# A row-maximum subtraction on POOL, moved to the head of its step, in a gated cross-attention with top-32 selection and a mixture of experts

## What was changed

In POOL's step the subtraction, with its two waits, stands first instead of after the two rounds of `take_out`, the `rsqrt` of the first norm, and the key spreading. In steps 0 to 15 POOL therefore waits for the row maximum of its own tile (made late in the step before) and for the transposes that read the same half of `z_sb` before it takes anything out.

```diff
             def step(k, par, kk, half, units):
                 if has(kk, 0):
+                    pool.wait_ge(max_ready, k + 1)
+                    if later(kk, 0, 2):
+                        pool.wait_ge(p_mm, k - 1)
+                    nc.gpsimd.tensor_tensor(z_sb[:, par].rearrange("p j (h n) -> p (j h) n", h=2), s_sb[:, par],
+                                            row_max[:, par].unsqueeze(2).to_broadcast([P, HEADS, N]),
+                                            ALU.subtract).then_inc(z_ready, 1)
                     take_out(k, par, 0)
                     take_out(k, par, 1)
...
-                if has(kk, 0):
-                    pool.wait_ge(max_ready, k + 1)
-                    if later(kk, 0, 2):
-                        pool.wait_ge(p_mm, k - 1)
-                    nc.gpsimd.tensor_tensor(z_sb[:, par].rearrange("p j (h n) -> p (j h) n", h=2), s_sb[:, par],
-                                            row_max[:, par].unsqueeze(2).to_broadcast([P, HEADS, N]),
-                                            ALU.subtract).then_inc(z_ready, 1)
```

## What the kernel has to compute

```python
# x (8, 256, 128), context (8, 64, 128), 16 heads of 8, top 32 of 64 keys
Q = heads(layernorm(x) @ Wq.T + bq); K = heads(ctx @ Wk.T + bk); V = heads(ctx @ Wv.T + bv)
scores = einsum('bhsd,bhnd->bhsn', Q, K) / sqrt(8)
top, idx = top_k(scores, 32)
att = softmax(top) @ V[idx]                       # per head
x = x + tanh(g_xattn) * (att @ Wo.T + bo)
y = layernorm(x)
probs = softmax(y @ w_router)                     # 8 experts, top 1
e = argmax(probs); moe = probs[e] * (relu(y @ w1[e] + b1[e]) @ w2[e] + b2[e])
x = x + tanh(g_ffn) * moe
```

## Where the time went without the edit

| | before |
|---|---|
| median of 3 runs | 406.1 us (401.86, 406.1, 407.52) |
| span of the profiled execution, first to last instruction | 398.5 us |
| PE busy | 288.7 us (72%) |
| DVE busy | 267.3 us (67%) |
| POOL busy | 197.5 us (50%) |
| ACT busy | 134.0 us (34%) |
| L478 `z_sb` on POOL, 16 times | 31.1 us, 1941 ns each |
| L789 `cross` on DVE, 16 times | 25.2 us, 1574 ns each |
| chain that ended last | PE 49%, DVE 21%, issue 14%, ACT 6% |

### Its profile

One profiled execution on the slowest core, in us unless ns is written; L12 is line 12 of the kernel. 1 busy time (PEld: TensorE's weight loads), 2 busy tenths in 40 slices (PEclk: granted clock), 3 DMA queues, 4 the chain that ended last, 5 costly groups with the idle time before them and its releaser, 6 DMA issues.

```text
span 398.5 us, 6871 instructions
## 1 busy us (share of the span) xinstructions
PE 288.7 (72%) x1504; PEld 207.7 (52%) x1504; DVE 267.3 (67%) x1519; ACT 134.0 (34%) x393; POOL 197.5 (50%) x280
## 2 busy tenths in 40 slices
PE   2696656857685584747498987898978886799920
PEld 0362434444463443435265755767657674699920
DVE  0296898897998989899998946978789214002002
ACT  2304222324232232413244443353433332366610
POOL 3664758465474845648463823464637213034034
PEclk9956656566565858668577857676688685599975
DMA  6499900000000000000522322232322201899433
GB/s 138 145 291 287 291 17 1 7 1 8 1 7 0 7 7 2 7 2 7 174 100 74 88 74 74 67 86 67 88 74 86 82 0 55 282 310 346 167 92 87
DMA packets 37980, 36.85 MB, mean 92 GB/s; under 512 B 4658, under 2 KB 33332, under 8 KB 37940
## 3 DMA queue, kind: packets, MB, share of 16 engines
q1 hardware_dynamic: 33840, 33.36, 27.4%
q0 software_dynamic: 1024, 2.10, 1.8%
q10 hardware_dynamic: 3076, 0.99, 1.1%
HBM read 23.07 MB, written 13.37 MB: 91 GB/s over the span
## 4 chain that ended last, share of the span: by engine, by line
PE 49%; DVE 21%; issue 14%; ACT 6%; POOL 3%; DMA 3%; SPq 1%; DVEq 1%; POOLq 0%; ACTq 0%
PE ps_s L923 10%; DVE ranks L616 9%; PE ps_y L882 6%; PE ps_h L873 5%; PE ps_att L977 3%; PE ps_y L884 3%; PE ps_att L994 2%; PE ps_front L1012 2%; PE ps_p L962 2%; PE ps_att L995 2%; PE ps_p L882 2%; PE ps_front L866 2%; DVE top_mark L625 2%; PE ps_s L873 2%; DVE hi L807 1%
## 5 line engine op out<-in xcount | busy, mean ns | idle before, releaser
L923 PE MATMUL ps_s<-kb,q_t 128*128 128x512 f32 (+1 forms) x64 | 61.1, 1067 | 1.6 <-POOL kb L421 0.9
L616 DVE MAX8 ranks<-pairs 128x8 f32<-128x32 f32 x512 | 50.7, 176 | 4.3 <-issue 3.6
L412 POOL TENSOR_SCALAR rstd<-mv 128x1 f32<-128x1 f32 x32 | 7.4, 232 | 88.8 <-DVE mv L842 85.2
L616 DVE MAX8 ranks<-rest 128x8 f32<-128x32 f32 x512 | 50.2, 171 | 1.2 <-POOL rest L459 1.2
L456 POOL TENSOR_TENSOR rest<-top_mark,lowest 128x512 f32<-128x512 bf16 x32 | 33.3, 1040 | 30.8 <-DVE top_mark L625 30.6
L459 POOL TENSOR_TENSOR rest<-rest,pairs 128x512 f32<-128x512 f32 x32 | 41.2, 1289 | 2.5
L977 PE MATMUL ps_att<-vb,p_t 128*128 128x18 f32 (+1 forms) x256 | 33.6, 275 | 10.8 <-ACT p_t L550 10.2
L717 DVE SCALAR_TENSOR_TENSOR x_all<-x_all,share_all 128x128 f32<-128x128 f32 x16 | 5.7, 355 | 52.5 <-DMA x_all<-ys,back 52.5
L977 PEld LDWEIGHTS ps_att<-vb,p_t 128*128 128x128 f32 x256 | 32.2, 204 | 13.8 <-issue 7.8
L447 POOL DMA_INDIRECT x_all<-ys,back x16 | 15.3, 954 | 43.0 <-DMA ys<-y_all 38.7
L625 DVE SCALAR_TENSOR_TENSOR top_mark<-pairs,ranks 128x512 bf16<-128x512 f32 x32 | 31.3, 978 | 4.3 <-issue 2.5
(11 more groups left out here) (131 smaller groups left out, 592.6 us busy)
## 6 DMA issues: line engine op xcount, KB each, us to landing
w_ring<-in_w SPq DMA_DIRECT2D x30, 578.0 KB, 4.4
xs<-zeros SPq DMA_DIRECT2D x2, 4544.0 KB, 25.5
xs_ring<-xs SPq DMA_DIRECT2D x30, 64.0 KB, 3.5
ys<-y_all SPq DMA_DIRECT2D x14, 128.0 KB, 4.2
out<-x_all SPq DMA_DIRECT2D x8, 128.0 KB, 2.0
x_all<-in_x SPq DMA_DIRECT2D x1, 896.0 KB, 4.4
ctx_twice<-in_ctx ACTq DMA_DIRECT2D x1, 512.0 KB
ctx_t<-in_ctx ACTq DMA_DIRECT2D x1, 256.0 KB, 4.0
```

What stands on the lines that cost most here:

```text
L616: last = nc.vector.max(ranks[:, g, 8 * r:8 * r + 8], src[:, g, :])
L923: mm = nc.tensor.matmul(ps_s[:, heads, :], q_t[:, nxt, :], kb[:, bass.ds(next_batch, 1), heads, :].rearrange("p a h n -> p (a h n)"), star ...
```

## Timing with the edit

Change in run time: +3.3%.

The changed kernel is slower: 419.0 us median against 405.56 us, ratio 1.0334 with a 95% interval of 1.023 to 1.0439. The prediction was 402 us with a range up to 407.5. Some executions of a kernel lay over 1.5% above its fastest; the medians given here are over all of them, and the ratios and intervals leave those out.

What follows compares the result with a forecast made beforehand. Steps 2 to 9 were taken as one loop through all engines. Their 3 to 5 us gain and 0 to 1 us from the later steps summed to about 4 us, giving 402 us, range 395.5 to 407.5.

Steps and rivals of the forecast that it cites:

- POOL's subtraction stalls `cross`: On DVE: `cross` takes 1.76 us beside POOL's subtraction instead of 0.377; the move removes about 1.38 us per step.
- steps 2 to 9 would gain 0.4 to 0.7 us each: Early steps, one loop through all engines: shorter `cross` less the added delay nets 3 to 5 us over eight steps.
- the delay of POOL: Steps 2 to 9: first take-out begins 1.53 us later, so DVE's fourth round waits 0.7 to 1.0 us.
- the late steps would give 0 to 1 us: Steps with expert units: chain runs through PE and ACT, not `cross`, so all together gain 0 to 1 us.
- The way to the other side: Subtraction beginning before the first mark holds it up to 1.4 us; eight steps lose about 1 us each; 414 us.
- My lag of 0.49 us: At the step's head: the subtraction begins only 0.49 us after DVE's first mark, which it holds where it begins first.

## Afterwards

### Why the prediction was wrong

The main cause of the slowdown: at the head of POOL's step the row-maximum subtraction (1.91 us) runs beside DVE's first mark, and DVE's mark does not finish while it runs. (The mark, `top_mark`, marks the best scores found so far. POOL's take-outs wait for it, and the routing index `idx`, for which PE waits, comes later in DVE's order.) A first mark of 0.69 us then takes up to 3.28 us. In the changed kernel this struck five of the six late steps (10 to 15, in which PE also runs expert work), 10.4 us in sum, and those six steps grew by 15.0 of the 19.0 us between the two profiled spans. In the late step examined (step 13), POOL itself waited 0.71 us for the held mark after its subtraction, and PE waited 1.47 us for `idx` (1.44 to 2.07 us in the four steps with a long first mark, at most 0.25 us there before); so it was the held mark that was late there, and not POOL. With the move made only in the late steps the kernel took 415.22 us against 402.43; with it made only in the early steps (0 to 9) 404.8 us, which is no difference when counted as the ratios are (401.15 against 401.29 us); with the subtraction of the late steps set still earlier, ahead of POOL's scatter, where it ended before the mark of step 13 began, 405.67 us; with the operation at the head but cut to one head in 16, 393.05 us.

The steps of the prediction, one by one:

- That POOL's subtraction stalls `cross` (the merge of the two sides) on DVE was right. With it gone from there, `cross` fell from a median of 1.76 to 0.38 us.
- That steps 2 to 9 would gain 0.4 to 0.7 us each, 3 to 5 us in all, was wrong. They went from 141.0 to 143.5 us. I priced the delay of POOL as a wait of DVE's fourth round for its input. In the early step examined (step 7) that wait did not come: the fourth round followed the third without a gap. What came was two longer holds on DVE, of the second mark (1.86 us in place of 1.20) and of `dl`, a 128x8 operation (1.22 us in place of 0.22), because POOL's take-outs ran later against DVE's program (the first began 2.82 us after the first mark's start, in place of 0.86). I had seen POOL hold a mark in the profile, and did not carry it over to the shifted schedule.
- That the late steps would give 0 to 1 us is the step that decided the miss. Half of it held: freeing `cross` there bought nothing; with the subtraction set ahead of the scatter, `cross` was free in those steps and they took 111.3 us against 111.6. But the hold on the first mark at the new place was put at nothing there, without a reason: I asked only what the old place had cost in those steps, and they grew by 15.0 us. In the step examined the scatter starts 0.45 us ahead of the first mark and the subtraction right behind it, so that it starts 0.69 us after the mark and holds it. The held mark is on the chain of waits there: `idx` comes 2.4 us later after the routing result (8.2 for 5.8 us), and PE waits for it.
- The way to the other side that I named, the subtraction holding the first mark, was the right mechanism at 414 us, but placed in eight early steps, at up to 1.4 us a time where up to 2.59 us was measured, and given too little weight (0.06 for slower by over 2%). That its 414 us lies near the 419.0 is luck: the early steps, on which it rests, lost 2.5 us and not 8. I took it that a mark that begins first would be safe. By the recorded starts it is not: marks that began 0.50 to 0.82 us ahead of the subtraction were held to its end (2.97 to 3.28 us in all), while those 0.86 us ahead and more, which were over before it started, were free. My lag of 0.49 us was thus no margin, and two early steps of the changed kernel (2 and 6) were struck as well.

The 10.4 us of held marks do not make the 15.0 us of the late steps. The only late step with a free first mark where the subtraction was long over (step 12) grew by 0.8 us, but steps 13 and 15 grew by 5.0 and 5.1 us, twice the 2.5 and 2.6 us by which their first marks were held. What makes up the rest is not shown. A candidate is PE: its mean granted clock there was 0.65 for 0.71 of full speed, between the levels of 1.2 and 2.4 GHz, and in step 12 the attention product took 3.59 us where it took 1.96 before. With idle matmuls in PE's waiting time that clock was 0.72, and the changed kernel took 410.95 us with them, but its interval (1.01 to 1.0317) overlaps that without them (1.023 to 1.0439). So part of the loss may be clock; its size is not settled.

The Trainium skill, page "SBUF — State Buffer", section "Who interferes with whom", says that a VectorE (DVE) instruction with two SBUF inputs contends with a GpSimd (POOL) instruction that reads SBUF, for a pair of ports that is an exclusive lock, and that a VectorE instruction with at most one SBUF input, outside its two-port modes, does not contend. The trace agrees: held marks and `cross`, with two inputs, end 0.28 to 0.57 us after POOL's pass, while sixteen MAX8 take about 1.6 us whether POOL works or not. The same section says that issue order decides who blocks. By the recorded starts this case differs, as the mark that begins 0.69 us earlier is the one that is held. But those starts do not settle it: the mark with a lag of 0.82 us, 0.69 us long when free, should have been over 0.13 us before POOL's recorded start, and was held all the same. POOL's starts in a profile are rough, and a scatter ran right ahead of the subtraction each time it held a mark that had begun first.

On the clock, the Trainium skill's page "TensorE: Matmul & The Clock Gate", Part 1, says that an idle TensorE is put at the lower level. The clock 0.07 higher with idle matmuls, in both kernels, agrees in direction.

### What to carry to other kernels

When a POOL pass is moved off a stalled DVE instruction, list the DVE instructions that POOL can hold (here the marks, `cross` and the small `dl`) and that it will run beside at the new place, in every stage of the kernel, and price the longest hold for each: POOL's length plus that of the instruction. A place is good if DVE then runs instructions that POOL does not hold (here MAX8), or is idle, not if DVE merely begins first: here a mark was safe when it was over 0.17 us before POOL's recorded start, and held when it would have been over only 0.13 us before it. Free time on POOL is no proof that a move is free.

### What the runs showed of the hardware

- A mark on DVE that started 0.50 to 0.82 us before POOL's subtraction, by the profile, still took until 0.55 to 0.57 us after its end: nearly its full free length of 0.69 us. One ahead by 0.86 us or more ran free. The other profiles agree: in the changed kernel with idle matmuls a mark 0.81 us ahead took 3.27 us, and with the move in the early steps alone one 0.86 us ahead took 0.69 us.
- POOL's scatter alone does not hold a mark: in step 13 of the kernel before they overlapped for 0.66 us, and the mark took 0.69 us.
- The hold goes both ways: the second pass of POOL's take-out (128x512) took 1.60 us in place of 1.27 in step 7 of the changed kernel, where a mark was still running at its start.
- A DVE operation of 128x8 elements (`dl`, 0.22 us when free) took 1.22 us beside a POOL pass: even a very short instruction pays for what is left of the other engine's.
- With six idle matmuls in each of steps 10 to 16, the mean granted clock of steps 10 to 15 of the kernel before was 0.78 in place of 0.71, and the kernel's time did not change measurably.
